# First two score stacks and their shift rows copied from SBUF to SBUF, and the idle matmuls ahead of the scores regrouped

**Trace summary.** One profiled execution on the slowest core, in us unless ns is written; L12 is line 12 of the kernel. 1 busy time (PEld: TensorE's weight loads), 2 busy tenths in 40 slices (PEclk: granted clock), 3 DMA queues, 4 the chain that ended last, 5 costly groups with the idle time before them and its releaser, 6 DMA issues.

```text
span 478.1 us, 7030 instructions
## 1 busy us (share of the span) xinstructions
PE 403.6 (84%) x2502; PEld 183.6 (38%) x2502; DVE 213.5 (45%) x437; ACT 296.5 (62%) x313; POOL 100.0 (21%) x101
## 2 busy tenths in 40 slices
PE   8983999999999999999999999988058899979500
PEld 2631322222222322223252232443024699879500
DVE  4750041244313442144438879588988112112163
ACT  3621799999999999999969989552000022213126
POOL 6000030000000000000000121021500767777602
PEclk9776999999999999999999999995579779989955
DMA  4289779956000660007601000000000148820063
GB/s 133 59 215 121 239 216 377 369 69 91 0 0 8 83 89 1 0 0 91 88 3 45 1 1 23 1 22 1 1 0 1 28 132 290 255 67 16 18 176 88
DMA packets 24005, 40.85 MB, mean 85 GB/s; under 512 B 4144, under 2 KB 16888, under 8 KB 23984
## 3 DMA queue, kind: packets, MB, share of 16 engines
q1 hardware_dynamic: 21872, 38.73, 32.8%
q0 software_dynamic: 2048, 1.72, 1.5%
q10 hardware_dynamic: 64, 0.13, 0.1%
HBM read 30.47 MB, written 11.01 MB: 87 GB/s over the span
## 4 chain that ended last, share of the span: by engine, by line
PE 61%; issue 11%; ACT 9%; DMA 7%; DVE 6%; SPq 2%; POOL 2%; ACTq 0%; POOLq 0%; DVEq 0%
PE PS L460 21%; PE PS L439 20%; ACT probs L713 7%; PE PS L622 5%; PE PS L644 2%; DMA xrow<-x_d,gidx 2%; PE PS L492 2%; DMA qst<-shift_d 2%; PE PS L627 2%; DMA kparts_d<-k_f 1%; PE PS L645 1%; PE PS L365 1%; PE PS L532 1%; POOL routed_d L1276 1%; PE PS L538 1%
## 5 line engine op out<-in xcount | busy, mean ns | idle before, releaser
L713 ACT ACTIVATE probs<-PS 128x1536 f32<-128x1536 f32 (+1 forms) x176 | 236.8, 1415 | 32.0 <-PE PS L439 29.9
L460 PE MATMUL PS<-probs,vst 128*32 128x512 f32 x1024 | 136.3, 605 | 0.2 <-ACT probs L713 0.2
L439 PE MATMUL PS<-qst,kst 34*128 34x512 f32 x512 | 122.4, 465 | 11.6 <-DMA qst<-shift_d 8.2
L439 PEld LDWEIGHTS PS<-qst,kst 34*128 34x128 f32 x512 | 50.2, 185 | 131.1 <-ACT probs L713 102.9
L911 DVE LOAD_MASK_SELECT den<-PS x16 | 0.2, 14 | 141.6 <-PE PS L460 141.6
L776 ACT ACTIVATE sil<-PS 128x320 f32<-128x320 f32 (+1 forms) x32 | 11.8, 370 | 75.3 <-PE PS L622 71.8
L913 DVE RECIPROCAL den<-den 128x512 f32<-128x512 f32 x16 | 53.6, 3353 | 0.6
L365 PE MATMUL PS<-zero 128*128 128x512 bf16 x155 | 44.0, 448 | 1.4 <-DVE zero L802 1.4
L1217 POOL COPY vst<-v_s 128x256 f32<-128x256 f32 x8 | 3.2, 399 | 176.6 <-PE PS L460 135.1
L1270 POOL DMA_INDIRECT xrow<-x_d,gidx x32 | 31.0, 970 | 38.5 <-issue 37.6
L460 PEld LDWEIGHTS PS<-probs,vst 128*32 128x32 f32 x1024 | 20.1, 108 | 47.4 <-issue 46.0
(11 more groups left out here) (197 smaller groups left out, 356.1 us busy)
## 6 DMA issues: line engine op xcount, KB each, us to landing
ring<-in_wgroups SPq DMA_DIRECT2D x16, 960.0 KB, 7.4
kst<-kparts_d SPq DMA_DIRECT2D x32, 128.0 KB
qst<-qparts_d SPq DMA_DIRECT2D x32, 128.0 KB
kparts_d<-k_high SPq DMA_DIRECT2D x4, 512.0 KB, 8.6
routed_d<-zero SPq DMA_DIRECT2D x8, 256.0 KB, 3.6
rt<-routed_d SPq DMA_DIRECT2D x8, 256.0 KB, 4.5
xT_s<-in_xT SPq DMA_DIRECT2D x2, 512.0 KB, 4.9
qparts_d<-q_high SPq DMA_DIRECT2D x2, 512.0 KB, 8.2
```

Source lines behind the costliest of these rows:

```text
L439: mm = pe.matmul(PS[:, 3 * (g % 2) + k % GU, :], kst[u][rows, pair, c * P:(c + 1) * P].bitcast(F32R), qst[u][rows, pair, ih * QH:(ih + 1) ...
L460: mm = pe.matmul(PS[32 * hd:32 * hd + 32, 6 + u, :], vst[u][:, c, hd, :], probs[:, of % ERING, k % GU, :], start=(c == 0), stop=(c == BT - 1),
L713: act.activation(probs[:, g % ERING, 0:n, :], PS[:, 3 * (g % 2):3 * (g % 2) + n, :], ACT.Exp, scale=SCALE).then_inc(s["exp_done"], 1)
```

**Old kernel.**

| what | value |
|---|---|
| time, median of 3 runs | 479.68 us (478.71 to 480.03) |
| the profiled execution: its own time | 479.92 us |
| its span in the trace | 478.1 us |
| mean granted TensorE clock | 0.909 of full speed |
| busy: PE, ACT, DVE, POOL | 403.6, 296.5, 213.5, 100.0 us |

**Task.**

```python
q = (x @ Wq + bq).reshape(B, S, H, Dh)
latent = x @ Wl + bl
k = (latent @ Wk + bk).reshape(B, S, H, Dh)
v = (latent @ Wv + bv).reshape(B, S, H, Dh)
scores = jnp.einsum('bihd,bjhd->bhij', q, k) * SCALE
attn = jax.nn.softmax(scores, axis=-1)
out = jnp.einsum('bhij,bjhd->bihd', attn, v).reshape(B, S, D)
x = _layernorm(x + (out @ Wo + bo))
x = _layernorm(x + _L0_ffn_ref(x, ...))
```

**Patch.**

- The projections' weight columns are permuted by VectorE (`wq_p`, `wk_p`), so that head pairs interleave along the partitions. The biases are loaded permuted, by DMAs that ScalarE issues. The DRAM layouts and the order of the heads in a stack follow; the stack of a group now has its pair of heads adjacent in DRAM.
- The first two stacks (it = 0, u = 0 and 1) are no longer loaded from DRAM. Once the parts of batch 0 exist, 32 DMAs copy them from `q_high`, `q_f`, `k_high` and `k_f` into the stacks, SBUF to SBUF: 16 for Q once Q's parts are there, 16 for K once K's are. Each moves 16 rows of 4 KB.
- The bound's row goes from `bound` to `qst` by four DMAs that ScalarE issues; the second shift row is zeroed by GpSimd.
- The stores to DRAM are issued behind those 32 DMAs. VectorE's split of batch 1 now waits for the two stacks as well as for the stores of batch 0.
- Idle matmuls: 18 become 4 + 10 around the gate's transpose, 20 become 2 ahead of the scores, and the 14 behind the first two groups are gone.

```diff
-WARM = 8, 18, 8, 10, 14, 14, 26, 20, 3, 20, 14
+WARM = 8, 10, 8, 10, 14, 14, 26, 20, 3, 2, 0, 4
...
-    c[:, C_HEAD:C_HEAD + QUAD] = np.arange(P)[:, None] // DH == np.arange(QUAD)
+    row, head = np.arange(P)[:, None], np.arange(QUAD)
+    c[:, C_HEAD:C_HEAD + QUAD] = (row // (2 * DH) == head // 2) & (row % 2 == head % 2)
...
-        kparts_d = dram("kparts_d", [B * H, 3 * DH, S], F32)
-        qparts_d = dram("qparts_d", [B * H, NSPLIT * DH, S], F32)
-        shift_d = dram("shift_d", [B * H, NSPLIT, S], F32)
+        kparts_d = dram("kparts_d", [B * H // 2, 3 * DH, 2, S], F32)
+        qparts_d = dram("qparts_d", [B * H // 2, NSPLIT * DH, 2, S], F32)
+        shift_d = dram("shift_d", [B * H // 2, NSPLIT, 2, S], F32)
...
+            wq_p, wk_p = sb("wq_p", [P, D], F32, region), sb("wk_p", [LAT, D], F32, region)
...
-            sp.dma_start(wq_s[:, :], Wq).then_inc(s["wqkv_in"], 16)
+            sp.dma_start(wq_s[:, :], Wq).then_inc(s["wqk_in"], 16)
             sp.dma_start(xT_s[:, S:T], xT[:, S:T]).then_inc(s["xT_in"], 16)
-            sp.dma_start(wk_s[:, :], Wk).then_inc(s["wqkv_in"], 16)
-            sp.dma_start(wv_s[0:LAT, :], Wv).then_inc(s["wqkv_in"], 16)
-            sp.dma_start(wv_s[LAT:LAT + 1, :], bv.rearrange("(a n) -> a n", a=1)).then_inc(s["wqkv_in"], 16)
-            sp.dma_start(bl_s[:, :], bl.rearrange("(n a) -> n a", a=1)).then_inc(s["bias_in"], 16)
-            sp.dma_start(bq_s[:, :], bq.rearrange("(n a) -> n a", a=1)).then_inc(s["bias_in"], 16)
-            sp.dma_start(bk_s[:, :], bk.rearrange("(n a) -> n a", a=1)).then_inc(s["bias_in"], 16)
+            sp.dma_start(wk_s[:, :], Wk).then_inc(s["wqk_in"], 16)
+            sp.dma_start(wv_s[0:LAT, :], Wv).then_inc(s["wv_in"], 16)
+            sp.dma_start(wv_s[LAT:LAT + 1, :], bv.rearrange("(a n) -> a n", a=1)).then_inc(s["wv_in"], 16)
...
-            def of_heads(rows_d, group, odd):
-
-                by_group = rows_d.rearrange("(g m a) r t -> g a r m t", m=HPG // 2, a=2)
-                return by_group[bass.ds(group, 1), odd].rearrange("g r m t -> (g r) m t")
+            def of_heads(rows_d, it, u, half):
+
+                return rows_d[bass.ds((it * 2 + u) * 2 + half, 1)].rearrange("g r m t -> (g r) m t")
 
             def load_products(it, u, done):
 
-                for odd in range(2):
-                    kg, qg = of_heads(kparts_d, it * 2 + u, odd), of_heads(qparts_d, it * 2 + u, odd)
+                for half in range(2):
+                    kg, qg = of_heads(kparts_d, it, u, half), of_heads(qparts_d, it, u, half)
                     for rep in range(NSPLIT):
-                        first = HALF_P * odd + rep * NSPLIT * DH
+                        first = HALF_P * half + rep * NSPLIT * DH
                         rows = slice(first, first + NSPLIT * DH)
                         sp.dma_start(kst[u][rows, :, :], kg[rep * DH:(rep + NSPLIT) * DH]).then_inc(done, 16)
                         sp.dma_start(qst[u][rows, :, :], qg).then_inc(done, 16)
 
-            def load_shift(it, u):
-                for odd in range(2):
-                    first = HALF_P * odd + PROD
-                    sp.dma_start(qst[u][first:first + NSPLIT, :, :], of_heads(shift_d, it * 2 + u, odd)
-                                 ).then_inc(stacks_in[u], 16)
+            def load_shift(it, u, done):
+                for half in range(2):
+                    first = HALF_P * half + PROD
+                    sp.dma_start(qst[u][first:first + NSPLIT, :, :], of_heads(shift_d, it, u, half)).then_inc(done, 16)
...
+            def first_products(which, u):
+
+                stack, f = ((qst, q_f), (kst, k_f))[which]
+                for half in range(2):
+                    rows = slice(QUAD * u + 2 * DH * half, QUAD * u + 2 * DH * (half + 1))
+                    for slot in range(2 * NSPLIT):
+                        src = high[which] if slot in ((0, 2), (0, 3))[which] else f[0]
+                        first = HALF_P * half + slot * DH
+                        sp.dma_start(stack[u][first:first + DH, :, :], src[rows, :]).then_inc(stacks_in[u], 16)
...
+            sp.wait_ge(s["q_parts_ready"], 2)
+            for u in range(2):
+                first_products(0, u)
+            sp.wait_ge(s["k_parts_ready"], 2)
+            for u in range(2):
+                first_products(1, u)
             store_parts(0)
-            sp.wait_ge(s["stack_set"], 4)
-            sp.wait_ge(s["q_stored"], 16 * 2)
-            sp.wait_ge(s["k_stored"], 16 * 3)
-            load_products(0, 0, stacks_in[0])
             sp.wait_ge(s["flag_ready"], 1)
             over = sp.alloc_register("over_sp")
             sp.reg_load(over, flag[0:1, 0:1])
-            sp.wait_ge(s["zero_stored"], 16)
-            sp.wait_ge(s["bound_stored"], 16 * B)
             with sp.If_ne(over, 0):
                 store_parts(1)
                 sp.wait_ge(s["q_stored"], 16 * 2 * B)
                 sp.wait_ge(s["k_stored"], 16 * 3 * B)
+                sp.wait_ge(s["zero_stored"], 16)
+                sp.wait_ge(s["bound_stored"], 16 * B)
...
-                    pe.wait_ge(s["wqkv_in"], 16 * 4)
+                    pe.wait_ge(s["w_permuted"], 2)
                 for c in range(2):
-                    pe.matmul(PS[:, q_bank[b] + c, :], wq_s[:, :], cols(b, c), start=True, stop=True).then_inc(s["q_ps"], 1)
+                    pe.matmul(PS[:, q_bank[b] + c, :], wq_p[:, :], cols(b, c), start=True, stop=True).then_inc(s["q_ps"], 1)
             for b in range(B):
                 for c in range(2):
                     pe.wait_ge(s["lat_ready"], 2 * b + c + 1)
-                    pe.matmul(PS[:, k_bank[b] + c, :], wk_s[:, :], lat_s[b][0:LAT, c * 512:(c + 1) * 512],
+                    pe.matmul(PS[:, k_bank[b] + c, :], wk_p[:, :], lat_s[b][0:LAT, c * 512:(c + 1) * 512],
                               start=True, stop=True).then_inc(s["k_ps"], 1)
             pe.wait_ge(s["lat_one"], 2)
+            pe.wait_ge(s["wv_in"], 32)
...
+            keep_warm(WARM[11], 5)
             pe.wait_ge(s["consts_in"], 16)
             pe.wait_ge(s["gate_ready"], 1)
             pe.transpose(PS[0:1, GATE_BANK, 0:B * QUAD], gate[:, :], ident[0:B * QUAD, 0:B * QUAD]).then_inc(s["gate_ps"], 1)
             keep_warm(WARM[1], 6)
...
-                    pe.wait_ge(stacks_in[u], 160 * it + 160)
+                    pe.wait_ge(stacks_in[u], 160 * it + 288)
                 for k in units_of(gl):
-                    c, pair, odd = k // HPG, k % HPG // 2, k % 2
-                    rows = slice(HALF_P * odd, HALF_P * odd + ROWS)
+                    c, pair, half_no = k // HPG, k % HPG // 2, k % 2
+                    rows = slice(HALF_P * half_no, HALF_P * half_no + ROWS)
...
-                        k = c * HPG + hd
+                        k = c * HPG + 2 * (hd % 2) + hd // 2
...
+            act.dma_start(bl_s[:, :], bl.rearrange("(n a) -> n a", a=1)).then_inc(s["bias_in"], 16)
+            for pair in range(2):
+                for dst, src in ((bq_s, bq), (bk_s, bk)):
+                    act.dma_start(dst[pair:P:2, :],
+                                  src.rearrange("(g m r a) -> m g r a", g=2 * HGS, m=2, a=1)[pair]).then_inc(s["bias_in"], 16)
             act.preload_act_table(ACT.Sqrt)
-            act.wait_ge(s["bias_in"], 48)
+            act.wait_ge(s["bias_in"], 80)
...
+            act.wait_ge(s["stack_set"], 8)
+            for u in range(2):
+                for half in range(2):
+                    row, head = HALF_P * half + PROD, HPG * u + 2 * half
+                    act.dma_start(qst[u][row:row + 1, :, :], bound[head:head + 2, :]).then_inc(stacks_in[u], 16)
             for b in range(B):
-                act.dma_start(shift_d[b * H:(b + 1) * H, 0, :], bound[b * QUAD:b * QUAD + H, :]).then_inc(s["bound_stored"], 16)
+                act.dma_start(shift_d[b * 2 * HGS:(b + 1) * 2 * HGS, 0, :, :], bound[b * QUAD:b * QUAD + H, :]
+                              ).then_inc(s["bound_stored"], 16)
             act.preload_act_table(ACT.Exp)
...
+            dve.wait_ge(s["wqk_in"], 32)
+            for w, permuted in ((wq_s, wq_p), (wk_s, wk_p)):
+                dve.tensor_copy(permuted[:, :].rearrange("k (g d m) -> k g d m", g=2 * HGS, m=2),
+                                w[:, :].rearrange("k (g m d) -> k g d m", g=2 * HGS, m=2)).then_inc(s["w_permuted"], 1)
...
+            for u in range(2):
+                dve.wait_ge(stacks_in[u], 288)
             dve.wait_ge(s["q_stored"], 16 * 2)
             dve.wait_ge(s["k_stored"], 16 * 3)
...
                     pool.memset(kst[u][first:first + NSPLIT, :, :], -1.0).then_inc(s["stack_set"], 1)
-            pool.wait_ge(s["stack_set"], 4)
+                    pool.memset(qst[u][first:first + NSPLIT, :, :], 0.0).then_inc(s["stack_set"], 1)
+            pool.wait_ge(s["stack_set"], 8)
```

(110 more changed lines are left out.)

**Predicted.** Bound taken: the round trip through DRAM. Group 2 of the scores at 34.2 us in place of 50.8 us saves 16.6 us, less 1 us for the clock leaves 15.6 us: 464.0 us, range 460.5 to 469.0 us.

**After the run.** Run time went up by 24.8%.

| | before | with the change |
|---|---|---|
| median | 479.86 us (478.71 to 481.25) | 598.85 us (595.28 to 602.74) |
| ratio to before, 95% interval | | 1.248 (1.238 to 1.258) |
| profiled execution: time, span | 479.92, 478.1 us | 601.49, 599.7 us |
| mean granted TensorE clock | 0.909 | 0.66 |

A forecast was written before the change was run, and what follows sets the result against it.

The forecast's parts named there:

- the clock may fall in it; I take 1 us off for that: Gap between the remaining burst's end near 30 us and the first scores near 32 us: a clock fall priced at 1 us.
- should end near 30 us: Idle matmuls left ahead of the scores: end near 30 us, as the old burst's weight loads quickened at 29.2 us.
- Stack 0, the operands of the first scores, there at about 32 us, with the bound's row last: Start of the scores: K copies there by about 31 us, the bound's row at about 32 us ending the wait.
- the stretch from the first scores to group 2: Start of the attention: three warm scores (0.67 us) and one exp (1.46 us), then group 2 at 34.2 us.
- not 0.46 us: Eight K copies of stack 0: issued at about 0.46 us each, from 23.1 to 26.8 us.
- not 3 to 4.5 us: K copies of stack 0: a landing of 3 to 4.5 us, so there by about 31 us.
- not at 23.1 us as forecast: End of the K projection: the last K part exists at 23.1 us, when issuing of the K copies begins.
- not 16.6 us: Group 2 of the scores: starts at 34.2 us in place of 50.8 us, 16.6 us less.
- Some 7 us of slack: Loads of the next iteration: they queue behind the weight ring, with some 7 us of slack expected.
- The attention and all behind it should shift as one block.: From group 2 of the scores on: the attention and all behind it move together with group 2's earlier start.
- The strongest way to slower: 32 copies one after another from 13 us, over 1 us apiece: first scores at 46 us, cold clock, about 481.5 us.

**Why the prediction was wrong.**

The forecast was 464.0 us, 15.6 us less than before; measured were 598.85 us, 119 us more.

**The main cause.** The change took away the 14 idle matmuls behind the first two groups of scores (the late burst), and without them the attention runs at half TensorE clock. Taken out of the kernel before alone, they made 480.2 us into 602.3 us. Put back into the changed kernel, with the eight loads of expert weights (the weight ring) issued later, they gave 471.2 us. The matmuls with the values took 957 to 968 ns on average without the burst and 605 ns with it. The two attention matmul groups together took 392.1 us of TensorE in the changed kernel against 258.7 us before, 133.4 us more.

**The step that failed: "the clock may fall in it; I take 1 us off for that".** The prediction saw that the clock could fall between the idle matmuls ahead of the scores and the first scores. It priced this at 1 us, as if a busy TensorE would soon regain its clock. The size was wrong by two orders: 133.4 us more matmul time. In the trace of the changed kernel the clock fell at about 34.7 us, and from 42 us on TensorE was 100% busy at 0.50 for some 330 us. The Trainium skill, in "TensorE: Matmul & The Clock Gate", Part 1, says that "activity releases the throttle"; the trace agrees for bursts of idle 128x128 matmuls (0.50 to 1.0 within the 14 of before) and disagrees for this attention's score matmuls of 34 rows and value matmuls of 32 columns. Being busy was not enough in the projections either: in the kernel before, the clock fell from 1.00 to 0.50 at about 18.9 us in the midst of the V projection (33 rows by 128 columns). Windows of it:

```profile
18.00:18.80 0.80, 0.80 (x9) 0.80 (x9) 0.44 (x1) 0.80 (x2) 0.00 (x0) 1.00 0.00 0
...
19.20:23.00 3.80, 3.80 (x21) 3.49 (x22) 3.43 (x6) 1.71 (x2) 0.00 (x0) 0.50 0.00 0
```

Which property of these matmuls keeps the clock down was not tried.

**The remaining burst ahead of the scores "should end near 30 us".** It ended at 30.8 us. But a burst ahead of the scores could not have done the work of the one behind them: with it lengthened to 38.1 us, so that the first scores ran at full clock, the kernel still took 599.7 us, because TensorE waits for the first exps (0.12 of a microsecond busy between 39 and 40 us) and the clock fell at about 40.6 us. In the sum of the prediction the stretch from the first scores to group 2 shrinks from 6.6 to 2.1 us. There the old late burst, 4.97 us long, is a cost and nothing else, although the windows of before show the clock rise from 0.50 to 1.0 inside it.

**Stack 0, the operands of the first scores, there at about 32 us, with the bound's row last** (the terms given add up to 32.3 us). It was there at 37.1 us, and the copies of K's parts ended the wait, not the bound's row. Two terms were too small. A copy cost SyncE 0.67 us to issue, 0.71 us from one to the next, and not 0.46 us. The last K copy of stack 0 landed 7.0 us after its issue began, and not 3 to 4.5 us; of this range only the 4.5 us came from a row, that of a store of the bound. Copying stack 0 first cut 2.8 us from the time between the last K part and the first scores (12.1 to 9.3 us), so that part was the queue of the other stack's Q copies. The last K part came at 25.0 us, and not at 23.1 us as forecast. That is no effect of the change: in the trace of the changed kernel with the late burst and the later ring it came at 23.1 us, and the stack was still there only at 36.1 us. What differs is where the clock fell in the V projection (about 17.6 us in the one, 19.6 us in the other). In all, group 2 started 9.6 us earlier in the trace of the changed kernel and not 16.6 us.

The copies moved at about 75 GB/s with a DMA share of 0.5, where the loads that they replace had a share of 1.0 at 120 GB/s. The Trainium skill, in "DMA: Bandwidth & Descriptors", section "Why a DMA increments its semaphore by 16 and not by 1", says that the number of DMA engines used is the largest that divides the slowest dimension of both sides, up to 16. By that rule a copy from 16 rows to 8 partitions uses 8 of 16; the trace's share of 0.5 agrees. No run here changed the shape to test it.

**"Some 7 us of slack" for the loads of the next iteration's stack, which queue behind the weight ring.** There was none. It was measured only once the clock was whole: with the late burst back and nothing else, the stack of iteration 1 landed 22.4 us after TensorE wanted it, the clock fell at about 107.1 us, and the kernel took 585.8 us. The prediction has no term for a move of the ring. It moved 17.1 us later in that trace, from 72.1 to 89.2 us, because 32 slow copies stood ahead of the stores of batch 0, and VectorE's split of batch 1, the stores of batch 1 and the ring follow those stores. In the changed kernel itself this is hidden: at half clock the attention needs its next stack later, and TensorE was busy for all of the 54 us from 76 to 130 us.

**"The attention and all behind it should shift as one block."** This holds only while no wait drops the clock. With the late burst and the ring moved it does hold: 471.2 us, ratio 0.982 (0.977 to 0.987), matmul means equal to those of before. From group 2 to the end that trace has 423.9 us, against 427.3 us before. So the copies, with the ring moved, were worth about 9 us; the kernel before with its ring moved was not run. The strongest way to slower that the prediction named was the 32 copies one after another at over 1 us each, with the first scores at 46 us and 481.5 us in all. The copies were slow, but not by that much (0.71 us apart, first scores at 37.1 us); the loss came from the line in the diff that was read as a saving.

**What to carry to other kernels.**

Before removing idle matmuls, read the granted clock in small windows around them: where it rises inside the burst and the real work behind it never raised it by itself, the burst sets the speed of the whole stage, not its own few microseconds. Price a hole in TensorE by what follows at half clock (here 392.1 us of attention matmuls in place of 258.7 us), and give the burst the place from which dense work follows at once. When a stage is started earlier, list every transfer that it will want next and look at what now stands ahead of it in the queue.

**What was not expected of the hardware.**

- A clock that stays at 0.50 with TensorE 100% busy for some 330 us, and stays at 1.0 on the same instructions for over 200 us once it is there. In the V projection it fell from 1.00 to 0.50 with TensorE 100% busy.
- Falls behind short holes. In the kernel with late burst, stack 0 copied first, and ring and zeros later, TensorE stood for 3.0 us from 71 us on and the clock fell at about 74.7 us. In the changed kernel with the longer burst ahead of the scores it stood for 1.3 us, between two groups of scores, and the clock fell at about 40.6 us. Both attentions then ran at half clock. The four executions of the first kernel took 469.3 to 582.9 us, 24% apart; that the hole makes this difference is not shown.
- Issuing a copy of 16 rows of 4 KB from SBUF to SBUF cost SyncE 0.67 us, against 0.42 us for a load of 128 KB from DRAM into a stack.
